# Sums of the softmax probabilities over four key tiles on GpSimd, one product with ones on TensorE

## The chip, the cores and the metric

One core of one Trainium2 chip runs the whole kernel. The metric is the time of one execution on the device in microseconds. All times of the trace are counted from the start of its span.

## What is computed

A pre-norm decoder block on x of shape (8, 512, 512) in float32, with three parts. Each adds to the running x:

1. Self-attention with one shared projection: `p = layernorm(x) @ Wv.T + bv`, 16 heads of 32, `softmax(p p^T / sqrt(32)) p`, then the output projection with Wo and bo.
2. Cross-attention to `ctx`, whose first 512 columns are keys and last 512 are values, with a bias per key and a mask by length: `softmax(q k^T / sqrt(32) + b + mask) v`.
3. A feed-forward part with 1536 hidden units: `silu(x Wg^T) * (x Wu^T)`, then Wd.

For this change only the softmax's denominator matters: for each of the 16 heads and 512 queries, the sum of `exp(score)` over 512 keys.

## The kernel before, in words

**Tiling.** The eight batches are done one after the other; a batch has self-attention (SA), then cross-attention (CA). A phase has four groups of four heads (`G`, `HG`). Scores are kept with keys on partitions, so a group has four key tiles of 128 keys (`kt`) and four heads (`j`), 16 units of 128 x 512 queries (`UNITS`). ScalarE writes `exp` of a unit to `probs[:, kt, j, :]`. `probs` holds one group; the next group overwrites it tile by tile.

**A group on the engines.** For each unit TensorE makes the scores once with queries on partitions (`maxima`, L701) for VectorE's row maxima (L1022), 23 steps ahead, and once with keys on partitions (`probs`, L720) for ScalarE's `exp` (L878). After each key tile TensorE multiplies the probabilities with the values (`values`, L741 in SA, L735 in CA). The denominators come from sums over partitions by a product with a 128 x 32 matrix of ones (L762). To spare TensorE half of them, GpSimd first adds key tile 0 to tile 1 and tile 2 to tile 3 (L1140), each as two instructions over two heads, 128 x 1024 elements. I call the two instructions of a key tile a pair. TensorE then accumulates two products of four matmuls in one bank of `work`: one over tile 1, the other over tile 3.

**What follows.** In SA, VectorE takes the reciprocals (L1036), GpSimd multiplies them with the attention's output (`divide`, L1148), ScalarE copies the quotient to half precision (L894) and GpSimd makes its remainder (`fold`, L1152) for the output projection (L791). In CA, ScalarE copies the denominators (`den_copy`, L890), TensorE transposes them and the output (L771, L779), VectorE divides (L1052), and GpSimd adds the residual (`back_add`, L1161).

**The order of the work** is written out by hand as one list of steps, and every engine walks the whole list and does its own part of each step, strictly in that order. `attention_steps` (L157) makes it: step n issues unit n's `probs`, and after it the `values` of a key tile two steps behind, so those of key tiles 1, 2 and 3 of a group stand in steps 9, 13 and 17 counted from the group's first. `DENOM1, DENOM2 = 3, 10` are the steps of the next group in which the two products stand. The other work lies between: in SA step 53 the reciprocal deviation of a normalization (`rstd`, L1115 to L1124), in CA step 46 that of the next batch's first normalization, whose transposes on TensorE (L661) stand in step 49. The last group's products stand in the list behind the phase, `end`: in SA behind three pieces of the feed-forward (except in the first batch), in CA behind two of the projections (L674).

**Waits around the sums.** The semaphore `sums` counts GpSimd's sums. ScalarE may overwrite key tiles 0 and 2 when their sums are done, tiles 1 and 3 when the product that read them is (`denom_done`).

Of the kernel before, what the change touches and what calls it, by code (L numbers as in the profile page):

```python
# [14 lines left out]
P = 128  # L15
B, S, D, H = 8, 512, 512, 16
DH = D // H
T = S // P
KD = D // P
G = 4  # L20
# [16 lines left out]
USES = 2 * G  # L37
UNITS = T * HG
# [54 lines left out]
def work_units(step):  # L93

    kind = step[0]
    if kind in ("denom", "down"):
        return [step[:3]] if step[3][0] == 0 else []
    if kind in ("proj", "out_proj", "shift", "back_d", "back_o", "gate_up"):
        return [step]
    return []  # L100
# [56 lines left out]
def attention_steps(x, head, late, end):  # L157
# [4 lines left out]
    for n in range(-LEAD, G * UNITS + LAG + 1):  # L162
# [25 lines left out]
        if 0 <= g < G - 1:  # L188
            if r == DENOM1:
                out.append(("denom", x, g, (0,)))  # L190
            elif r == DENOM2:
                out.append(("denom", x, g, (1,)))
                if x == SA:

                    divides = {n + 1 + q * (2 if g == 0 else 1): ("divide", g, (q,)) for q in range(T)}
            elif x == CA and r == DENOM2 + 1:
                out.append(("den_copy", g))
            elif x == CA and r > DENOM2 + 2:
                out += ([("back_d", g)], [("back_r", g), ("back_o", g)], [("back_add", g)])[r - DENOM2 - 3]
# [20 lines left out]
def batch_steps(first, last):  # L220
# [15 lines left out]
    if first:  # L236
# [4 lines left out]
        + b[:3] + [[("denom", SA, 3, (0, 1)), ("divide", 3, (0, 1, 2, 3))]]  # L241
# [15 lines left out]
    if first:  # L257
# [5 lines left out]
        pr[:2] + [[("denom", CA, 3, (0, 1)), ("den_copy", 3)]] + pr[4:6] + [[("back_d", 3), ("back_r", 3)]]  # L263
# [23 lines left out]
def build(nc, x, ctx, ctx_kT, lens, wvT, bv, woT, bo, key_bias, wgT, wuT, wdT, positions, row_consts, out):  # L287
# [15 lines left out]
    with ExitStack() as es:  # L303
# [319 lines left out]
        def _(pe):  # L623
# [3 lines left out]
            def do(step, at, w):  # L627
                kind = step[0]

                def claim(key):  # L630

                    need(pe, work_free[w.bank(key)], w.free(key, at))
                    return work[:, w.bank(key), :]
# [113 lines left out]
                elif kind == "denom":  # L747

                    _, x_, g, parts = step  # L750
                    u = G * x_ + g
                    key = ("denom", x_, g)
                    bank = work[:, w.bank(key), :]
                    for half in parts:
                        if half == 0:
                            claim(key)
                        pe.wait_ge(sums, at.count(4 * USES, 4 * u + 2 + 2 * half))
                        slot = 1 + 2 * half
                        for i in range(HG):

                            summed = probs[:, slot, i, :] if x_ == CA else probs[:, slot, :, P * i:P * (i + 1)]
                            last = nc.tensor.matmul(bank[DH * i:DH * (i + 1), :], ones[:], summed,  # L762
                                                    start=half == 0, stop=half == 1)
                        last.then_inc(denom_done, 1)
# [65 lines left out]
        def _(act):  # L830
# [7 lines left out]
            def do(step, at, w):  # L838
# [27 lines left out]
                elif kind == "probs":  # L866
# [6 lines left out]
                    if kt % 2 == 0 and j % 2 == 0:  # L873
                        need(act, sums, at.count(4 * USES, 4 * (u - 1) + kt + j // 2 + 1))
                    elif kt % 2 and j == 0:
                        need(act, denom_done, at.count(2 * USES, 2 * (u - 1) + 1 + kt // 2))
# [8 lines left out]
                elif kind == "den_copy":  # L885
                    g = step[1]
                    key = ("denom", CA, g)
                    act.wait_ge(denom_done, at.count(2 * USES, 2 * (G + g + 1)))
# [36 lines left out]
        def _(dve):  # L925
# [27 lines left out]
            def do(step, at, w):  # L953
# [75 lines left out]
                elif kind == "divide":  # L1029
                    _, g, quarters = step  # L1030
                    bank = w.bank(("denom", SA, g))
                    if quarters[0] == 0:
                        need(dve, div_done, at.count(G, g))
                        dve.wait_ge(denom_done, at.count(2 * USES, 2 * (g + 1)))
# [58 lines left out]
        def _(pool):  # L1093
# [10 lines left out]
            def do(step, at, w):  # L1104
# [29 lines left out]
                elif kind == "values" and step[3] % 2:  # L1134
# [4 lines left out]
                    for j in (0, 2):  # L1139
                        nc.gpsimd.tensor_tensor(probs[:, kt, j:j + 2], probs[:, kt - 1, j:j + 2],  # L1140
                                                probs[:, kt, j:j + 2], ALU.add).then_inc(sums, 1)
# [60 lines left out]
```

## Time and profile before

| | |
|---|---|
| median of three runs | 2021.8 us (2017.35 to 2028.48) |
| the profiled execution's time | 2024.54 us |
| its span | 2022.8 us |
| TensorE, matmuls busy | 1748.5 us, 86% |
| VectorE busy | 1313.5 us, 65% |
| GpSimd busy | 943.5 us, 47% |
| ScalarE busy | 856.9 us, 42% |
| mean granted TensorE clock | 0.971 of full speed |

### The profile page before, as it was taken

How to read it: one execution, taken by the hardware profiler on the slowest of the kernel's cores; microseconds unless marked ns; L12 is line 12 of the kernel's file. 1: busy time of each engine (PE TensorE's matmuls, PEld its weight loads, DVE VectorE, ACT ScalarE, POOL GpSimd, SP SyncE). 2: the span in 40 equal slices, each digit the busy share in tenths (PEclk: the TensorE clock that was granted, in tenths of full speed). 3: DMA queues.
4: the chain of work that ended last, by engine and by line, in shares of the span. 5: the costliest groups of instructions: out<-in, count | busy, mean ns of one | idle time of the engine just before them, and what ended most of it. 6: DMA issues, size and time to landing. Idle time of an engine off the chain costs nothing. (4 is left out here: it accounts for less than half of the span.)

```text
span 2022.8 us, 34424 instructions
## 1 busy us (share of the span) xinstructions
PE 1748.5 (86%) x13632; PEld 848.3 (42%) x13632; DVE 1313.5 (65%) x2275; ACT 856.9 (42%) x1743; POOL 943.5 (47%) x738
## 2 busy tenths in 40 slices
PE   3776988899888988889888898989988898888979
PEld 2231253533535244352544425344353533535246
DVE  4656657675675756667576775767567675676733
ACT  1361725435263443625335262443525444262532
POOL 1271734636255353745437273472735636274442
PEclk9696999999999999999999999999999999999989
DMA  4432140210512004120221204021040210411000
GB/s 144 129 103 72 32 126 22 52 35 2 131 31 51 22 22 120 37 51 6 62 81 41 52 1 126 17 51 41 2 131 17 52 35 2 115 42 38 14 1 22
DMA packets 96914, 107.84 MB, mean 53 GB/s; under 512 B 13625, under 2 KB 75449, under 8 KB 95697
## 3 DMA queue, kind: packets, MB, share of 16 engines
q1 hardware_dynamic: 96754, 105.64, 19.5%
q8 instruction: 108, 1.77, 0.4%
q14 instruction: 52, 0.43, 0.1%
HBM read 46.58 MB, written 8.41 MB: 27 GB/s over the span
## 5 line engine op out<-in xcount | busy, mean ns | idle before, releaser
L1140 POOL TENSOR_TENSOR probs<-probs 128x1024 f32<-128x1024 f32 x256 | 603.2, 2378 | 540.4 <-PE attn L741 270.2
L1022 DVE TENSOR_REDUCE negmax<-score_a 128x1 f32<-128x512 f32 x1024 | 660.3, 684 | 193.6 <-PE score_a L701 190.4
L878 ACT ACTIVATE probs<-score_b 128x512 f32<-128x512 f32 x1024 | 565.7, 596 | 338.8 <-PE score_b L720 331.5
L701 PE MATMUL score_a<-k_stack,q_stack 99*128 99x512 f16 (+1 forms) x1024 | 395.9, 398 | 105.7 <-DVE negmax L1022 66.9
L720 PE MATMUL score_b<-q_stack,k_stack 100*128 100x512 f16 (+1 forms) x1024 | 339.6, 385 | 9.7 <-ACT probs L878 9.5
L701 PEld LDWEIGHTS score_a<-k_stack,q_stack 99*128 99x128 f16 (+1 forms) x1024 | 99.2, 97 | 434.8 <-DVE negmax L1022 360.4
L1167 POOL TENSOR_TENSOR hid<-hraw,hid 128x256 f16<-128x256 f32 x192 | 128.0, 671 | 220.5 <-ACT hid L913 220.5
L805 PE MATMUL work<-x3T,wg 128*128 128x256 f16 x1536 | 202.1, 275 | 17.9 <-issue 11.7
L822 PE MATMUL work<-wd,hid 128*128 128x512 f16 x768 | 195.2, 381 | 7.9 <-DVE res L1087 7.9
L805 PE MATMUL work<-x3T,wu 128*128 128x256 f16 x1536 | 201.0, 274 | 0.0
L1076 DVE SCALAR_TENSOR_TENSOR th<-th,work 128x256 f32<-128x256 f32 x192 | 80.3, 418 | 151.7 <-ACT th L907 151.5
L907 ACT ACTIVATE th<-work 128x256 f32<-128x256 f32 x192 | 73.6, 384 | 229.0 <-PE work L805 229.0
L805 PEld LDWEIGHTS work<-x3T,wg 128*128 128x128 f16 x1536 | 147.4, 98 | 50.6 <-issue 14.9
L805 PEld LDWEIGHTS work<-x3T,wu 128*128 128x128 f16 x1536 | 151.3, 99 | 18.3
L741 PE MATMUL attn<-probs,v_self 128*32 128x128 f32 x4096 | 141.7, 280 | 14.3 <-ACT probs L878 13.5
L735 PE MATMUL attn<-probs,v_ctx 128*32 128x512 f32 x1024 | 136.4, 605 | 13.6 <-ACT probs L878 13.5
L762 PE MATMUL work<-probs,ones 128*32 128x512 f32 x1024 | 136.2, 614 | 10.0 <-POOL probs L1140 8.0
L720 PEld LDWEIGHTS score_b<-q_stack,k_stack 100*128 100x128 f16 (+1 forms) x1024 | 97.0, 99 | 110.9 <-ACT probs L878 60.3
L741 PEld LDWEIGHTS attn<-probs,v_self 128*32 128x32 f32 x4096 | 106.1, 111 | 60.7 <-ACT probs L878 32.6
L1036 DVE RECIPROCAL den<-work 128x128 f32<-128x128 f32 x128 | 115.6, 930 | 22.8 <-PE work L762 22.8
L661 PE MATMUL score_a<-ident,xn 128*128 128x128 f32 x384 | 63.4, 293 | 58.4 <-DVE xn L988 33.6
L822 PEld LDWEIGHTS work<-wd,hid 128*128 128x128 f16 x768 | 74.3, 98 | 94.2 <-DVE res L1087 10.6
(77 smaller groups left out, 1455.8 us busy)
## 6 DMA issues: line engine op xcount, KB each, us to landing
k_stack<-pqT SPq DMA_DIRECT2D x96, 128.0 KB
q_stack<-pqT SPq DMA_DIRECT2D x96, 128.0 KB, 2.4
q_stack<-actT SPq DMA_DIRECT2D x192, 64.0 KB, 2.0
k_stack<-pqT SPq DMA_DIRECT2D x96, 96.0 KB
xin<-in_x SPq DMA_DIRECT2D x32, 256.0 KB, 9.4
res<-in_x SPq DMA_DIRECT2D x8, 1024.0 KB, 5.8
v_ctx<-in_ctx SPq DMA_DIRECT2D x8, 1024.0 KB, 8.6
keyT<-in_ctx_kT SPq DMA_DIRECT2D x32, 256.0 KB, 2.7
```

The source lines that it names most:

```text
L701: nc.tensor.matmul(score_a[:, n % 2, :], q_stack[0:K_MAX[x_], g, j, P * t:P * (t + 1)], k_stack[0:K_MAX[x_], g, j, :], start=True, stop=Tr ...
L720: nc.tensor.matmul(score_b[:, n % 3, :], k_stack[0:rows, g, j, P * kt:P * (kt + 1)], q_stack[0:rows, g, j, :], start=True, stop=True).then ...
L735: last = nc.tensor.matmul(attn[DH * j:DH * (j + 1), :], v[:, kt, DH * h:DH * (h + 1)], probs[:, kt, j, :], start=kt == 0, stop=kt == T - 1)
L741: last = nc.tensor.matmul(attn[DH * i:DH * (i + 1), P * j:P * (j + 1)], v[:, kt, DH * h:DH * (h + 1)], probs[:, kt, j, P * i:P * (i + 1)], ...
L762: last = nc.tensor.matmul(bank[DH * i:DH * (i + 1), :], ones[:], summed, start=half == 0, stop=half == 1)
L805: last = nc.tensor.matmul(bank[:, HALF * half:HALF * (half + 1)], wt[:, k, P * m:P * (m + 1)], x3T[:, a, k, :], start=k == 0 and a == 0, s ...
L822: last = nc.tensor.matmul(bank, hid[:, a, m, P * tt:P * (tt + 1)], wd[:, m, :], start=m == 0 and a == 0, stop=m == MH - 1 and a == 1)
L878: nc.scalar.activation(probs[:, kt, j, :], score_b[:, n % 3, :], ACT.Exp, scale=(1.0 / (SP_ * SP_ * DH ** 0.5), 1.0 / CA_SCORE)[x_]).then_ ...
L1022: nc.vector.tensor_reduce(negmax[:, g % 2, T * j + t:T * j + t + 1], score_a[:, n % 2, :], AX_X, ALU.max, negate=True).then_inc(max_done, 1)
L1036: last = nc.vector.reciprocal(den[:, P * q:P * (q + 1)], work[:, bank, P * q:P * (q + 1)])
L1140: nc.gpsimd.tensor_tensor(probs[:, kt, j:j + 2], probs[:, kt - 1, j:j + 2], probs[:, kt, j:j + 2], ALU.add).then_inc(sums, 1)
L1167: nc.gpsimd.tensor_tensor(hid[:, 1, m, :], hraw[:, m % 2, :], hid[:, 0, m, :], ALU.subtract).then_inc(hid_lo, 1)
```

## The change

GpSimd adds key tile 0 to 1, that sum to tile 2, and that to tile 3: three pairs for a group instead of two, each pair after the `values` of its tile, and with a wait for the sum before it. TensorE makes one product with ones over tile 3, in step 10 of the next group (or in the `end`), instead of two in steps 3 and 10. ScalarE may overwrite tiles 0 to 2 when the sum that read them is done, and tile 3 when the product is.

```diff
+SUMS = 2 * (T - 1)
...
-            if r == DENOM1:
-                out.append(("denom", x, g, (0,)))
-            elif r == DENOM2:
-                out.append(("denom", x, g, (1,)))
+            if r == DENOM2:
+                out.append(("denom", x, g))
...
-        + b[:3] + [[("denom", SA, 3, (0, 1)), ("divide", 3, (0, 1, 2, 3))]]
+        + b[:3] + [[("denom", SA, 3), ("divide", 3, (0, 1, 2, 3))]]
...
-        pr[:2] + [[("denom", CA, 3, (0, 1)), ("den_copy", 3)]] + pr[4:6] + [[("back_d", 3), ("back_r", 3)]]
+        pr[:2] + [[("denom", CA, 3), ("den_copy", 3)]] + pr[4:6] + [[("back_d", 3), ("back_r", 3)]]
...
-                    for half in parts:
-                        if half == 0:
-                            claim(key)
-                        pe.wait_ge(sums, at.count(4 * USES, 4 * u + 2 + 2 * half))
-                        slot = 1 + 2 * half
-                        for i in range(HG):
-
-                            summed = probs[:, slot, i, :] if x_ == CA else probs[:, slot, :, P * i:P * (i + 1)]
-                            last = nc.tensor.matmul(bank[DH * i:DH * (i + 1), :], ones[:], summed,
-                                                    start=half == 0, stop=half == 1)
-                        last.then_inc(denom_done, 1)
+                    claim(step)
+                    pe.wait_ge(sums, at.count(SUMS * USES, SUMS * (u + 1)))
+                    for i in range(HG):
+                        summed = probs[:, T - 1, i, :] if x_ == CA else probs[:, T - 1, :, P * i:P * (i + 1)]
+                        last = nc.tensor.matmul(bank[DH * i:DH * (i + 1), :], ones[:], summed, start=True, stop=True)
+                    last.then_inc(denom_done, 1)
...
-                    if kt % 2 == 0 and j % 2 == 0:
-                        need(act, sums, at.count(4 * USES, 4 * (u - 1) + kt + j // 2 + 1))
-                    elif kt % 2 and j == 0:
-                        need(act, denom_done, at.count(2 * USES, 2 * (u - 1) + 1 + kt // 2))
+                    if kt < T - 1 and j % 2 == 0:
+                        need(act, sums, at.count(SUMS * USES, SUMS * (u - 1) + 2 * kt + j // 2 + 1))
+                    elif kt == T - 1 and j == 0:
+                        need(act, denom_done, at.count(USES, u))
...
-                elif kind == "values" and step[3] % 2:
+                elif kind == "values" and step[3] > 0:
 
                     _, x_, g, kt = step
                     u = G * x_ + g
                     pool.wait_ge(values_done, at.count(USES * T, T * u + kt + 1))
                     for j in (0, 2):
+                        if kt > 1:
+                            pool.wait_ge(sums, at.count(SUMS * USES, SUMS * u + 2 * (kt - 2) + j // 2 + 1))
                         nc.gpsimd.tensor_tensor(probs[:, kt, j:j + 2], probs[:, kt - 1, j:j + 2],
                                                 probs[:, kt, j:j + 2], ALU.add).then_inc(sums, 1)
```

The other edits only fit `work_units`, `den_copy` and `divide` to one count of `denom_done` for a group.

## Rows read from the trace of the kernel before

**Rows 1.** Windows, SA and CA of one batch: start:end, us, busy us by engine, clock.
```profile
core 0: us, PE busy (x) PEld busy (x) DVE busy (x) ACT busy (x) POOL busy (x), PEclk, DMA share, GB/s
1046.69:1108.98 62.29, 56.26 (x667) 27.13 (x666) 44.74 (x68) 36.79 (x72) 44.73 (x26) 0.97 0.15 38
...
1165.48:1220.65 55.17, 51.56 (x311) 16.56 (x310) 35.64 (x58) 34.10 (x66) 42.67 (x21) 1.00 0.01 2
```
**Rows 2.** The page's groups: the sums, the products with ones; busy us, mean ns.
```profile
L1140 POOL TENSOR_TENSOR probs<-probs 128x1024 f32<-128x1024 f32 x256 | 603.2, 2378 | 540.4 <-PE attn L741 270.2
...
L762 PE MATMUL work<-probs,ones 128*32 128x512 f32 x1024 | 136.2, 614 | 10.0 <-POOL probs L1140 8.0
```
**Rows 3.** Timeline of TensorE in SA: start, us, line, operation, count.
```profile
1049.31 1.08 PE L741 MATMUL attn<-probs,v_self 128*32 128x128 f32 x32
...
1052.46 1.08 PE L741 MATMUL attn<-probs,v_self 128*32 128x128 f32 x32
...
1054.45 1.06 PE L762 MATMUL work<-probs,ones 128*32 128x512 f32 x8
...
1056.42 1.08 PE L741 MATMUL attn<-probs,v_self 128*32 128x128 f32 x32
```
**Rows 4.** Timeline of GpSimd in SA, same columns, then its idle time before.
```profile
1046.69 4.91 POOL L1140 TENSOR_TENSOR probs<-probs 128x1024 f32<-128x1024 f32 x2 [17.69 <-PE attn L741]
...
1060.78 4.67 POOL L1140 TENSOR_TENSOR probs<-probs 128x1024 f32<-128x1024 f32 x2 [2.44 <-PE attn L741]
...
1073.63 1.26 POOL L1148 TENSOR_TENSOR attn_div<-attn_raw,den 128x512 f32<-128x512 f32 x1
1075.63 1.15 POOL L1152 TENSOR_TENSOR actT<-attn_div,actT 128x512 f16<-128x512 f32 x1 [0.74 <-ACT actT L894]
1078.21 4.66 POOL L1140 TENSOR_TENSOR probs<-probs 128x1024 f32<-128x1024 f32 x2 [1.43 <-PE attn L741]
...
1092.78 0.19 POOL L1115 TENSOR_TENSOR rs<-mv,powers 128x1 f32<-128x1 f32 x1
...
1094.41 1.21 POOL L1152 TENSOR_TENSOR actT<-attn_div,actT 128x512 f16<-128x512 f32 x1 [0.39 <-ACT actT L894]
...
1104.31 4.67 POOL L1140 TENSOR_TENSOR probs<-probs 128x1024 f32<-128x1024 f32 x2
```
**Rows 5.** Timeline of ScalarE and TensorE in SA and behind it.
```profile
1074.92 0.63 ACT L894 ACTIVATE actT<-attn_div 128x512 f16<-128x512 f32 x1 [0.42 <-POOL attn_div L1148]
...
1082.78 1.08 PE L741 MATMUL attn<-probs,v_self 128*32 128x128 f32 x32 [0.66 <-ACT probs L878]
...
1112.50 2.76 PE L791 MATMUL work<-wo,actT 128*128 128x512 f16 x12 [1.31 <-DVE hraw L1080]
```
**Rows 6.** Timeline of GpSimd in CA.
```profile
1165.48 4.66 POOL L1140 TENSOR_TENSOR probs<-probs 128x1024 f32<-128x1024 f32 x2 [24.39 <-PE attn L735]
...
1198.43 0.20 POOL L1115 TENSOR_TENSOR rs<-mv,powers 128x4 f32<-128x4 f32 x1
...
1199.70 1.27 POOL L1161 TENSOR_TENSOR res<-res,attn_div 128x512 f32<-128x512 f32 x1
1200.92 5.06 POOL L1140 TENSOR_TENSOR probs<-probs 128x1024 f32<-128x1024 f32 x2
...
1216.00 4.65 POOL L1140 TENSOR_TENSOR probs<-probs 128x1024 f32<-128x1024 f32 x2
```
**Rows 7.** Timeline of TensorE in CA and behind it.
```profile
1201.40 0.63 PE L661 MATMUL score_a<-ident,xn 128*128 128x128 f32 x4 [1.02 <-DVE xn L988]
...
1221.11 1.92 PE L762 MATMUL work<-probs,ones 128*32 128x512 f32 x16
```
**Rows 8.** First batch, end of SA: TensorE's timeline, one window's granted clock.
```profile
149.81 1.94 PE L762 MATMUL work<-probs,ones 128*32 128x512 f32 x8 [4.05 <-POOL probs L1140]
...
151.68 3.19 PE L791 MATMUL work<-wo,actT 128*128 128x512 f16 x12
...
160.47 5.28 PE L791 MATMUL work<-wo,actT 128*128 128x512 f16 x12 [5.17 <-POOL actT L1152]
...
150.00:152.00 2.00, 2.00 (x9) 0.14 (x4) 0.00 (x0) 0.00 (x0) 1.84 (x5) 0.50 0.00 0
```

More of the change, by code:

```diff
@@ L95, in work_units @@
     kind = step[0]
-    if kind in ("denom", "down"):
+    if kind == "down":
         return [step[:3]] if step[3][0] == 0 else []
-    if kind in ("proj", "out_proj", "shift", "back_d", "back_o", "gate_up"):
+    if kind in ("denom", "proj", "out_proj", "shift", "back_d", "back_o", "gate_up"):
         return [step]
@@ L747, in do @@
                 elif kind == "denom":
-                    _, x_, g, parts = step
+                    _, x_, g = step
                     u = G * x_ + g
-                    key = ("denom", x_, g)
-                    bank = work[:, w.bank(key), :]
-                    for half in parts:
-                        if half == 0:
-                            claim(key)
-                        pe.wait_ge(sums, at.count(4 * USES, 4 * u + 2 + 2 * half))
-                        slot = 1 + 2 * half
-                        for i in range(HG):
-                            summed = probs[:, slot, i, :] if x_ == CA else probs[:, slot, :, P * i:P * (i + 1)]
-                            last = nc.tensor.matmul(bank[DH * i:DH * (i + 1), :], ones[:], summed,
-                                                    start=half == 0, stop=half == 1)
-                        last.then_inc(denom_done, 1)
+                    bank = work[:, w.bank(step), :]
+                    claim(step)
[4 more added lines that the diff above has]
+                    last.then_inc(denom_done, 1)
                 elif kind == "back_d":
@@ L887, in do @@
                     key = ("denom", CA, g)
-                    act.wait_ge(denom_done, at.count(2 * USES, 2 * (G + g + 1)))
+                    act.wait_ge(denom_done, at.count(USES, G + g + 1))
                     need(act, back_d, at.count(G, g))
@@ L1033, in do @@
                         need(dve, div_done, at.count(G, g))
-                        dve.wait_ge(denom_done, at.count(2 * USES, 2 * (g + 1)))
+                        dve.wait_ge(denom_done, at.count(USES, g + 1))
                     for q in quarters:
```

## The prediction

> **What bounds the kernel now.** I read the groups of the page first, then cut one batch of the loop (the fifth, from 1046 us on) into windows, and then read each engine's timeline inside it. The eight batches repeat one pattern of 241 us, so one is read closely and the others are compared with it.
>
> In the windows [rows 1] the reader is to see that TensorE is the busiest engine of both attention phases: 56.26 of 62.29 us in the self-attention window (first sum of probabilities to the end of the last), 51.56 of 55.17 us in the cross-attention one. GpSimd is busy for 44.73 and 42.67 us there, so it has 17.6 and 12.5 us to spare. That spare time is what the change spends. The groups [rows 2] give the prices: one sum is 2378 ns in the mean, two of them (a pair, one key tile) 4.68 us in most of [rows 4, 6], and 4.68 is used below; the products with ones keep TensorE 136.2 us in all.
>
> **What TensorE gains.** Each group loses 4 of its 8 matmuls with ones. The trace shows what a product of four costs in place [rows 3]: the key tile from 1049.31 to 1052.46 holds none and takes 3.15 us, the next one, from 1052.46 to 1056.42, holds one and takes 3.96. So a product is worth 0.8 us, not its 1.06 us of busy time, because VectorE's maxima catch up beside it. In a group whose two products stand back to back (the last of a phase, 1.92 us [rows 7]) one of them goes, 1.92 - 1.06 = 0.86 us. A batch has six of the first kind and two of the second, 6.5 us, and eight batches 52 us. This is the whole gain, if nothing takes it back.
>
> **What GpSimd loses.** A group has three pairs instead of two: one more of 4.68 us, four more in a phase, 18.7 us. GpSimd's busy time of the window becomes 63.4 us where 62.29 were there, and 61.4 where 55.17 were [rows 1]. It cannot fit: even without a single wait GpSimd ends 1.1 us late in the first and 6.2 us late in the second. The added wait before each sum is for the sum two instructions earlier on GpSimd itself, which has ended by then; I cost it at nothing, and at most the 0.2 us by which a first pair is longer (4.91 us [rows 4]). The semaphore arithmetic costs nothing, the numbers of waits on ScalarE stay.
>
> The queue of GpSimd is strictly in order, so I walk it, pair by pair, from the first sum on.
>
> Self-attention [rows 4, 5]. Group 0's three pairs end at 1046.69 + 4.91 + 2 x 4.68 = 1060.96; the next group's first pair began at 1060.78 before, so already there is no gap left. Group 1's three end at 1075.0, where the divide began at 1073.63 before: the divide ends at 1076.3. ScalarE stands in its own queue before the copy of that quotient (it began at 1074.92, after 0.42 us of wait); now it begins at 1076.3, and the exponentials behind it, and with them the values product of group 2, come 0.65 us later than before. Here the products saved so far are spent. Group 2: first pair at 1078.21 + 0.65 = 1078.9 to 1083.5; the second waits for its values product (1082.78 + 0.65, and 1.2 us until its sum starts) and runs 1084.6 to 1089.3; divide to 1090.6, third pair to 1095.2, the reciprocal deviation (1092.78 to 1094.02 before, 1.24 us) to 1096.5 and the fold to 1097.6. Group 3: two pairs to 1107.0, divide to 1108.3, third pair to 1113.0, against 1108.98 before. Behind that pair stand the fold, the reciprocal deviation and a hidden tile on GpSimd, on which VectorE and through it TensorE's output projection at 1112.50 already waited (1.31 us on VectorE [rows 5]). So the end of the phase moves by 4.0 us, and the half product saved before it brings nothing.
>
> Cross-attention [rows 6, 7], in the times of before. Group 0's pairs end at 1165.48 + 3 x 4.68 = 1179.5. Group 1: two pairs to 1188.9, the addition of the residual (1.27) to 1190.2, third to 1194.8. Group 2: two pairs to 1204.2. **Only then** comes the reciprocal deviation of the next batch's normalization, which ran from 1198.43 before and let the next instruction begin at 1199.70: it ends at 1205.5. TensorE's transposes at 1201.40 came 1.7 us after it and had already waited 1.02 us for VectorE; they stand in TensorE's order in front of everything else and now come at 1207.2. That is 5.8 us, the largest single loss, and it is a wait for GpSimd's queue, not for its sums. Group 3 starts from its values product, 5.8 us later, at 1214.4: two pairs to 1223.8, the addition to 1225.1, third pair to 1229.8. The product with ones, which began at 1221.11 and ended at 1223.0, ends at 1230.8: 7.8 us late, the half product included. The projections, the copies and the loads of the next batch follow from there, so nothing behind gives it back.
>
> **The sum.** Seven batches at 4.0 us in self-attention; the first batch has no feed-forward pieces before its last product, which already waited 4.05 us for the sum [rows 8], so the queue only grows there: 2 us. Eight cross-attentions at 7.8 us (the last has no normalization in the queue, but GpSimd is full throughout; I take the same). 7 x 4.0 + 2 + 8 x 7.8 = 92 us. The 52 us of products are inside this: where GpSimd sets the time, they only make TensorE wait earlier.
>
> **TensorE's clock.** The granted clock was 0.50 (1.2 GHz) in the window behind the 4.05 us wait of the first batch, and the output projection there took 3.19 us [rows 8] against 2.76 us at 1112.50 [rows 5]: 0.43 us for one stall. The change makes two stalls of several us in a batch. I take 0.43 for each of 16, 7 us; the bounds are 0 and, if as much as the 2.5 us by which the slowest of these projections (5.28 us, at 160.47 [rows 8]) exceeded the others is lost each time, 40 us. The Trainium skill (TensorE: Matmul & The Clock Gate, "HAM oscillation — how this bites in real kernels") has idle gaps between bursts of matmuls bring the low clock back; by that rule alone each stall is followed by a slow stretch, which is the rival C below, and the row of the first batch agrees.
>
> Together 99 us: 2024.5 + 99 = 2124 us for the profiled execution, which lay 2.7 us above the median of the three runs shown; against that median 2121 us.
>
> **What VectorE and GpSimd do to each other.** The pair at 1200.92 took 5.06 us beside VectorE's normalization [rows 6], 0.38 more than the others. If all 64 added pairs met that, it would be 24 us; if none, 0. The new pairs lie beside maxima and exponentials like the old, so I take 0. The Trainium skill (GPSIMD Engine Reference, "Key points") says that GpSimd shares its SBUF interfaces with VectorE, with contention from VectorE's instructions in a 2-port mode or with two SBUF inputs; by it the figure of 24 us is the worst case, and the one longer pair agrees.
>
> **Rivals.**
> A (forecast): the queue walk above. Chance 0.78, 2100 to 2150 us.
> B: only the missing time of GpSimd counts, without the waits stacked in its queue: 8 x (1.1 + 6.2) = 58 us, less 0.86 us of product after each of eight cross-attentions: +51, about 2073 us. For it: the walk is exact to some 0.5 us per step at best, and ScalarE has slack. Against: the reciprocal deviation stands behind two pairs in the written order. Chance 0.10.
> C: the slow clock follows every stall and stretches what is bound by TensorE: 92 + 40 = 132 us, 2155 us; with the longer pairs a little more. Chance 0.07.
> D, the other side: the sums are late but nobody needs them in time, and TensorE keeps its gain, 52 us, 1970 us. The place that decides it is ScalarE's third key tile and the product in step 10 of the next group, where the sums are due; the point is a pair that costs less than 12.5 / 4 = 3.1 us in cross-attention and 17.6 / 4 = 4.4 us in self-attention. No pair in the walk took less than 4.65 us [rows 6]. Chance 0.02.
> E: the product removed was hidden already and GpSimd catches up in the ends of the phases, so that both cancel: about 2022 us. Chance 0.03.
>
> **How the numbers follow.** About 0.5% (10 us) is what a measurement of this kernel can tell from no change. Only D is faster (0.02), E is within (0.03), A, B and C are slower (0.95). The time is A's, 2121 us. The range takes in A with its bounds, B's value and most of C: 2072 to 2156 us.
>
> **What the profile after would show.** The sums: 384 instead of 256, still 2.3 to 2.4 us each, in GpSimd's windows with almost no gap; TensorE's products with ones 512 instead of 1024. A's marks: a wait of 5 to 7 us of TensorE before the transposes in cross-attention, put down to VectorE and behind it to GpSimd; a wait of some 4 to 6 us before the last product of each cross-attention, put down to GpSimd; ScalarE waiting longer for the quotients; a batch of about 253 us instead of 241. B would show the wait before the last product but the transposes hardly later. C would show a granted clock of 0.5 behind each stall. I am wrong if a batch stays near 241 us, or if the sums get slower than 2.5 us each.

## The result

The changed kernel takes 2164.57 us (median of 4 runs, 2152.53 to 2166.86), the kernel before 2022.67 (4 runs): ratio 1.0689, 95% interval 1.0639 to 1.0739. The forecast was 2121 us in a range of 2072 to 2156. The direction came as forecast, and so did the delay in GpSimd's queue. The size did not, and the time lies outside the range. The profiled executions are 2166.4 and 2024.54 us, 141.9 us apart, where the sum had 99. The mean granted clock fell from 0.971 to 0.931.

The page's groups of the changed kernel, and two of TensorE's waits (us in total, times, longest in us):

```profile
L1137 POOL TENSOR_TENSOR probs<-probs 128x1024 f32<-128x1024 f32 x384 | 904.8, 2390 | 464.8 <-PE attn L734 237.5
...
L756 PE MATMUL work<-probs,ones 128*32 128x512 f32 x512 | 86.0, 748 | 56.8 <-POOL probs L1137 56.7
```
```profile
PE score_a L660 <- DVE xn L983: 80.2, 35, 5.7
PE work L756 <- POOL probs L1137: 56.7, 40, 7.5
```

Against [rows 2] the sums went from 256 to 384 at the same price, 2.39 us for 2.38. The products halved in number, but one matmul of them rose from 614 to 748 ns: many now run at the low clock. Then the two phases of the fifth batch (its first sum is at 1116.37 us here, at 1046.69 before), the same windows as [rows 1]:

```profile
core 0: us, PE busy (x) PEld busy (x) DVE busy (x) ACT busy (x) POOL busy (x), PEclk, DMA share, GB/s
1116.37:1186.01 69.64, 57.07 (x644) 27.55 (x642) 47.49 (x69) 37.20 (x74) 63.85 (x34) 0.93 0.12 34
1243.91:1309.86 65.95, 52.76 (x288) 17.69 (x286) 36.12 (x60) 33.93 (x66) 60.84 (x29) 0.92 0.01 1
```

GpSimd is busy for 63.85 and 60.84 us, as the prediction worked out (63.4 and 61.4). Its window is 7.4 us longer in self-attention and 10.8 in cross-attention. TensorE is not busy for less time, though it makes fewer matmuls, and the clock stands at 0.93 and 0.92. GpSimd's timeline follows the walk closely at first. The rows are from self-attention (to 1150.27) and then from cross-attention:

```profile
1116.37 28.03 POOL L1137 TENSOR_TENSOR probs<-probs 128x1024 f32<-128x1024 f32 x12 [17.69 <-PE attn L740]
1144.37 1.26 POOL L1145 TENSOR_TENSOR attn_div<-attn_raw,den 128x512 f32<-128x512 f32 x1
...
1150.27 4.66 POOL L1137 TENSOR_TENSOR probs<-probs 128x1024 f32<-128x1024 f32 x2 [2.75 <-PE attn L740]
...
1282.19 0.19 POOL L1110 TENSOR_TENSOR rs<-mv,powers 128x4 f32<-128x4 f32 x1
...
1294.73 9.30 POOL L1137 TENSOR_TENSOR probs<-probs 128x1024 f32<-128x1024 f32 x4 [5.03 <-PE attn L734]
```

The first six pairs of sums are one block of 28.03 us (28.3 in the walk), and the divide begins 28.0 us behind the first sum. From there on GpSimd is later than in the walk: group 2 begins at 33.9 us, where the walk had 32.2 (1078.9 less 1046.69). In cross-attention the deviation begins 38.3 us behind the first sum (38.7 in the walk), but the last group starts at 50.8 us instead of 48.9 (1214.4 less 1165.48).

What lies in between is TensorE's timeline, and the granted clock beside it:

```profile
1146.84 0.61 PE L700 MATMUL score_a<-k_stack,q_stack 96*128 96x512 f16 x1 [3.53 <-DVE negmax L1017]
1147.23 1.06 PE L719 MATMUL score_b<-q_stack,k_stack 97*128 97x512 f16 x2
1148.23 1.94 PE L740 MATMUL attn<-probs,v_self 128*32 128x128 f32 x32
...
1169.71 0.73 PE L660 MATMUL score_a<-ident,xn 128*128 128x128 f32 x4 [2.01 <-DVE xn L983]
...
1170.79 1.93 PE L756 MATMUL work<-probs,ones 128*32 128x512 f32 x8
...
1189.52 4.29 PE L784 MATMUL work<-wo,actT 128*128 128x512 f16 x12 [2.31 <-DVE hraw L1075]
...
1285.15 1.09 PE L660 MATMUL score_a<-ident,xn 128*128 128x128 f32 x4 [5.67 <-DVE xn L983]
...
1289.51 1.94 PE L734 MATMUL attn<-probs,v_ctx 128*32 128x512 f32 x8
...
1310.01 1.94 PE L756 MATMUL work<-probs,ones 128*32 128x512 f32 x8 [2.74 <-POOL probs L1137]
```
```profile
1147.00:1149.00 2.00, 2.00 (x19) 0.88 (x21) 1.52 (x3) 1.03 (x2) 0.52 (x1) 0.50 0.42 131
1149.00:1151.00 2.00, 2.00 (x30) 0.95 (x26) 0.00 (x0) 0.05 (x2) 0.73 (x1) 0.50 0.04 8
1151.00:1153.00 2.00, 2.00 (x10) 0.34 (x7) 0.10 (x1) 0.60 (x1) 2.00 (x2) 0.50 0.00 0
...
1171.00:1175.00 4.00, 3.94 (x44) 1.13 (x37) 2.52 (x4) 2.26 (x6) 3.07 (x2) 0.68 0.00 0
...
1190.00:1194.00 4.00, 4.00 (x13) 1.75 (x12) 3.37 (x5) 0.00 (x0) 0.70 (x1) 0.57 0.00 0
...
1289.00:1291.00 2.00, 2.00 (x10) 0.20 (x8) 2.00 (x3) 1.33 (x3) 0.70 (x1) 0.50 0.00 0
...
1310.00:1312.00 2.00, 1.99 (x9) 0.34 (x10) 0.00 (x0) 0.00 (x0) 0.00 (x0) 0.51 0.00 0
```

The reader is to see five low stretches (granted clock near 0.50) in one batch, each behind a wait of TensorE (3.53, 2.01, 2.31, 5.67 and 2.74 us). A values or a ones product takes 1.94 us there instead of 1.06 to 1.08, and the output projection 4.29 instead of 2.76 [rows 5]. The wait ahead of the transposes is 5.67 us, as forecast (5 to 7). The wait ahead of the last product of cross-attention is 2.74 us, not the 4 to 6 forecast. The low clock behind each stall is the mark that the prediction gave to its rival C: it is the work behind the waits that was priced too low.

Two low stretches were there before the change. One lies between this batch and the next (0.57 from 1265 to 1269 us). The other stands in the middle of self-attention, and its product with ones took 1.94 us then already. The kernel before:

```profile
1076.10 0.39 PE L701 MATMUL score_a<-k_stack,q_stack 96*128 96x512 f16 x1 [1.79 <-DVE negmax L1022]
...
1078.79 1.94 PE L762 MATMUL work<-probs,ones 128*32 128x512 f32 x8
```
```profile
1077.00:1081.00 4.00, 4.00 (x44) 1.33 (x38) 0.82 (x3) 1.48 (x3) 2.79 (x2) 0.57 0.15 56
```

The prediction did not have this wait in the middle of self-attention at all; the change lengthens it to 3.53 us. Ahead of the maxima that TensorE waits for there, VectorE makes the low half of a group's keys. The rows are of the kernel before, then of the changed one:

```profile
1073.62 1.82 DVE L1067 SCALAR_TENSOR_TENSOR pqT<-keyT,pqT 128x512 f16<-128x512 f32 x1 [0.57 <-ACT pqT L902]
```
```profile
1142.61 3.57 DVE L1062 SCALAR_TENSOR_TENSOR pqT<-keyT,pqT 128x512 f16<-128x512 f32 x1 [0.57 <-ACT pqT L897]
...
1157.41 1.49 DVE L1062 SCALAR_TENSOR_TENSOR pqT<-keyT,pqT 128x512 f16<-128x512 f32 x1
```
```profile
1156.01 2.35 POOL L1137 TENSOR_TENSOR probs<-probs 128x1024 f32<-128x1024 f32 x1 [1.07 <-PE attn L740]
1158.31 2.81 POOL L1137 TENSOR_TENSOR probs<-probs 128x1024 f32<-128x1024 f32 x1
```

Beside an idle GpSimd this instruction takes 0.62 us (at 1085.35 us of the kernel before). In the middle of self-attention it ends 0.5 us after GpSimd's divide in both kernels (1075.44 after 1074.89, 1146.18 after 1145.63). The one at 1157.41 us ends 0.5 us after the first sum of a pair (1158.90 after 1158.36), and the second sum of that pair takes 2.81 us instead of 2.35. So beside GpSimd's work this instruction ends just behind one of GpSimd's. The Trainium skill (SBUF — State Buffer, "Who interferes with whom") says that a VectorE instruction with two SBUF inputs contends with a GpSimd instruction that reads SBUF; of VectorE's 2-port modes it says that whoever issues first gets the shared ports "for the whole instruction" and the other blocks. The rows agree with a block, here for a form with two inputs. At 1142.61 it spanned the rest of the last sum and the whole divide, more than one instruction.

Added up over all batches, a phase being the time from its first sum to the end of its last in GpSimd's timeline (the start and the end of the run are in the line of cross-attention's end). The forecast's 7.8 us for a cross-attention are the end of its last product; its last sum ends 9.15 us late in the walk (1229.8 less 1220.65), and the stretch behind is 1.35 us shorter, so the forecast is split here in that way:

| stretch | forecast, us | measured, us |
|---|---|---|
| eight self-attention phases | 30 | 54.2 |
| eight cross-attention phases | 73.2 | 82.8 |
| self-attention's end to cross-attention | 0 | 8.6 |
| cross-attention's end to self-attention, start and end of the run | -10.8 | -3.8 |
| clock, forecast as a sum of its own | 7 | in the lines above |
| together (rounded) | 99 | 141.7 |

### The profile page after: what moved, and what is told of

Its sections match the earlier page's. It is cut to its first block and busy times, and to the rows that moved or that the text cites. A ratio compares the mean times of both kernels' runs of the same rounds, so it can differ in the third digit from the quotient of the medians.

```text
span 2164.5 us, 33735 instructions
## 1 busy us (share of the span) xinstructions
PE 1763.2 (81%) x13120; PEld 862.2 (40%) x13120; DVE 1330.6 (61%) x2275; ACT 853.1 (39%) x1743; POOL 1238.9 (57%) x866
## 5 line engine op out<-in xcount | busy, mean ns | idle before, releaser
L1137 POOL TENSOR_TENSOR probs<-probs 128x1024 f32<-128x1024 f32 x384 | 904.8, 2390 | 464.8 <-PE attn L734 237.5
L719 PE MATMUL score_b<-q_stack,k_stack 100*128 100x512 f16 (+1 forms) x1024 | 357.7, 404 | 11.3 <-ACT probs L873 11.1
L660 PE MATMUL score_a<-ident,xn 128*128 128x128 f32 x384 | 74.3, 330 | 104.7 <-DVE xn L983 80.2
L740 PE MATMUL attn<-probs,v_self 128*32 128x128 f32 x4096 | 146.6, 286 | 14.9 <-ACT probs L873 13.9
L734 PE MATMUL attn<-probs,v_ctx 128*32 128x512 f32 x1024 | 143.3, 633 | 17.1 <-ACT probs L873 17.0
L740 PEld LDWEIGHTS attn<-probs,v_self 128*32 128x32 f32 x4096 | 110.1, 114 | 62.3 <-issue 31.3
L844 ACT ACTIVATE actT<-score_a 128x512 f16<-128x512 f32 x64 | 38.2, 598 | 239.1 <-PE score_a L660 238.6
L756 PE MATMUL work<-probs,ones 128*32 128x512 f32 x512 | 86.0, 748 | 56.8 <-POOL probs L1137 56.7
```

Source lines behind the costliest of these rows:

```text
L719: nc.tensor.matmul(score_b[:, n % 3, :], k_stack[0:rows, g, j, P * kt:P * (kt + 1)], q_stack[0:rows, g, j, :], start=True, stop=True).then ...
L734: last = nc.tensor.matmul(attn[DH * j:DH * (j + 1), :], v[:, kt, DH * h:DH * (h + 1)], probs[:, kt, j, :], start=kt == 0, stop=kt == T - 1)
L740: last = nc.tensor.matmul(attn[DH * i:DH * (i + 1), P * j:P * (j + 1)], v[:, kt, DH * h:DH * (h + 1)], probs[:, kt, j, P * i:P * (i + 1)], ...
```

## The experiments

Three theories stand after the result. Q: GpSimd's queue makes the lateness, and the product saved is worth little. C: the low clock behind the stalls adds what is missing. P: the saved products are worth the 52 us forecast and are in the 142. Each time is a median, and each ratio is to the kernel before on the same chip; behind it stands its 95% interval. What a run gives back is taken from the median of the changed kernel, whose own runs lie 14 us apart; by the ratios e4, e5 and e6 give 25, 24 and 14 us where 31, 29 and 19 stand below.

**e1_one_product.** Only TensorE's half of the change; GpSimd's work as before:

```diff
-                        slot = 1 + 2 * half
+                        if half == 0:
+                            continue
...
+                            summed = ident[:].unsqueeze(1).broadcast_to([P, T, P])
+                            last = nc.tensor.matmul(..., ones[:], summed, start=True, stop=True)
-                        last.then_inc(denom_done, 1)
+                        last.then_inc(denom_done, 2)
```

> The kernel before with one product with ones for a group and GpSimd's two pairs as they were; the product reads a constant in place of the sums, so the output leaves the denominators out. Theory P (a product costs TensorE 0.8 us where it stands, 52 us in all): 1970 us, ratio to before 0.974. Rival (the removed product was hidden beside VectorE and ScalarE): 2015 to 2022 us, ratio above 0.995.

Measured: 2003.73 us, ratio 0.9923 (0.9894 to 0.9953), clock 0.961. This is neither of the two values: the products removed give 17 us, a third of the 52. A batch takes 238.9 us in the mean, where it takes 241.2 in the kernel before.

**e2_idle_pair.** GpSimd's half alone: the kernel before with a third pair of sums that nobody on TensorE needs.

```diff
+                elif kind == "values" and step[3] == 2:
+                    _, x_, g, kt = step
+                    pool.wait_ge(values_done, at.count(USES * T, T * (G * x_ + g) + kt + 1))
+                    for j in (0, 2):
+                        nc.gpsimd.tensor_tensor(probs[:, kt, j:j + 2], probs[:, kt, j:j + 2],
+                                                probs[:, kt, j:j + 2], ALU.add).then_inc(third, 1)
```

> The kernel before with both products, and a third pair of additions on GpSimd at key tile 2 (the tile plus itself, so the output counts that tile twice in the denominators) for which nobody but GpSimd's own next sum waits. Theory Q (GpSimd's in-order queue sets the time, its added 4.68 us per group is the whole change): as slow as the changed kernel or up to 20 us slower, 2155 to 2185 us, ratio 1.065 to 1.08. Rival R (the loss comes from the chain of dependences, sum after sum and the product behind all of them): under 2080 us, ratio below 1.03.

Measured: 2101.07 us, ratio 1.04 (1.0374 to 1.0426). It lies between the two windows and does not decide, since the added sum was too cheap: with one tile as both inputs an instruction took 1927 ns instead of 2374.

**e7_idle_pair_full.** The same with a second input from another tensor (`ident`, repeated), so that the price is the real one. In both kernels the added term gets into the denominators.

> The kernel before with a third pair on GpSimd that nobody waits for, as in e2, but with two different inputs (the tile plus a unit matrix, so the denominators are off), since a pair with one and the same input took 3.73 us in place of 4.68. Theory Q (GpSimd's time alone): 64 times 0.95 us more than e2's 2101 us, 2155 to 2175 us. Rival R (the chain of dependences makes the rest of the loss): 2100 to 2115 us.

Measured: 2143.84 us, ratio 1.0609 (1.0588 to 1.063), clock 0.947; an added sum took 2425 ns. GpSimd's four added pairs a phase, with both products kept and nothing moved on TensorE, give 123 of the 142 us. The time lies below Q's window and far above the rival's. So most of the loss comes from GpSimd's longer queue, with the low clock that it brings. Not all: the changed kernel with its product made twice (e3, next) has as many sums and matmuls as this one and takes 31 us more (2174.48). That part belongs to what e7 leaves out, the product's later place, the chain of sum after sum and ScalarE's other waits; no run divides it.

**e3_product_twice.** The changed kernel with its product made twice, so that it has as many as before.

```diff
-                        last = nc.tensor.matmul(..., ones[:], summed, start=True, stop=True)
+                        for k in range(2):
+                            last = nc.tensor.matmul(..., ones[:], summed, start=True, stop=True)
```

> The changed kernel, its product with ones made twice over in step 10. Theory Q (TensorE only waits for GpSimd, so its saved product is worth little): 2165 to 2185 us, ratio 1.07 to 1.08. Rival (TensorE still keeps its gain of 52 us beside a larger loss): 2205 to 2220 us, ratio 1.09 to 1.10.

Measured: 2174.48 us, ratio 1.0762 (1.0737 to 1.0787), clock 0.943 instead of 0.931. Giving back every product saved costs 10 us (15 by the two ratios), so that is all they were worth in this kernel, as Q expects. P is out.

**e4_filled_stalls.** The changed kernel with matmuls of no use ahead of three of its stalls:

```diff
+                    if t == 0 and ln < 3 and (at.reg is not None or at.off >= 0):
+                        fill(bank, 20 if ln == 1 else 8)
...
+                        if x_ == CA and g == G - 1:
+                            fill(bank, 10)
```

> The changed kernel with matmuls on constants in three of TensorE's waits: 20 ahead of the first transposes of cross-attention (4.3 us of a wait of 5.7), 10 ahead of the last product of cross-attention (2.2 of 2.7), 8 ahead of the first transposes of self-attention (1.7 of 2.0). Theory C (the low clock behind the stalls makes up the part of the loss that the queue walk lacks, 45 us): the granted clock stays near 1.0 behind them and 20 to 35 us come back, 2130 to 2145 us, ratio 1.053 to 1.061. Rival (the clock is a mark of the stalls and costs little, 7 us): 2155 to 2165 us, ratio 1.065 to 1.07.

Measured: 2134.01 us, ratio 1.0566 (1.0534 to 1.0598), clock 0.958. TensorE, the busiest engine, has 284 matmuls more, and the kernel is 31 us faster. The filler before the transposes, and the transposes:

```profile
1515.71 4.49 PE L656 MATMUL score_a<-wv 128*128 128x512 f16 x20
1521.37 0.66 PE L667 MATMUL score_a<-ident,xn 128*128 128x128 f32 x4 [1.17 <-DVE xn L992]
...
1524.94 1.06 PE L741 MATMUL attn<-probs,v_ctx 128*32 128x512 f32 x8
```
```profile
1520.00:1524.00 4.00, 1.34 (x8) 0.66 (x8) 4.00 (x3) 1.57 (x3) 4.00 (x3) 1.00 0.00 0
1524.00:1528.00 4.00, 3.96 (x26) 1.52 (x30) 3.37 (x5) 3.15 (x7) 2.03 (x1) 1.00 0.00 0
```

The data come no sooner, but the granted clock stays at 1.00, the transposes take 0.66 us instead of 1.09 and the values product behind them 1.06 instead of 1.94. This cross-attention phase takes 63.66 us, as do four others within 0.03, 8.5 more than before; the walk, which knew no clock, had 9.15 for this stretch. Two phases took 65.23 and 66.32 us: there the filler did not hold the clock (0.50 in windows behind the transposes). So the clock cost some 31 us of the changed kernel's time. Whether it makes the whole of the 42 us that the forecast lacks, the run does not show, as two of the five low stretches had no filler.

**e5_deviation_first.** The changed kernel; GpSimd makes the pair of key tile 2 of cross-attention's group 2 behind the deviation of the next batch's normalization.

```diff
+                if step[:4] == ("values", CA, 2, 2) and not (at.reg is None and at.off == B - 1):
+                    held.append((step, at, w))
+                    return
+                do_now(step, at, w)
+                if held and step[0] == "rstd" and step[1] == 1:
+                    do_now(*held.pop())
```

> The changed kernel, GpSimd's pair for key tile 2 of cross-attention's third group done behind the reciprocal deviation instead of ahead of it, in seven batches; every engine does the same work. Theory Q (that pair in front of the deviation keeps TensorE's transposes waiting, and GpSimd stands idle for 5.0 us right after): 4.7 us a batch and the slow clock behind the wait come back, 33 to 45 us, 2120 to 2132 us, ratio 1.048 to 1.055. Rival T (GpSimd's total work sets the time, order or not): 10 us at most, above 2155 us.

Measured: 2135.96 us, ratio 1.0568 (1.0541 to 1.0594), clock 0.937: this gives back 29 us, short of the 33 to 45 and far over the rival's 10. Order alone, with the same work on every engine, is worth a fifth of the loss. The transposes still wait:

```profile
1263.28 0.63 PE L660 MATMUL score_a<-ident,xn 128*128 128x128 f32 x4 [2.14 <-DVE xn L983]
1265.77 1.09 PE L660 MATMUL score_a<-ident,xn 128*128 128x128 f32 x4 [1.42 <-DVE xn L983]
```
```profile
1265.00:1269.00 4.00, 3.23 (x14) 1.20 (x14) 4.00 (x4) 2.10 (x5) 4.00 (x3) 0.50 0.00 0
```

Two shorter waits, 2.14 and 1.42 us, are still followed by the low clock. That can be where the missing part went; it was not measured.

**e6_key_one_input.** The changed kernel with the keys' low half made from one input; it leaves the keys' remainder out of the scores.

```diff
-                    nc.vector.scalar_tensor_tensor(pqT[:, 1, g, :], keyT[:], SP_, pqT[:, 0, g, :],
-                                                   ALU.mult, ALU.subtract).then_inc(key_lo, 1)
+                    nc.vector.tensor_scalar(pqT[:, 1, g, :], keyT[:], 0.0, None, ALU.mult).then_inc(key_lo, 1)
```

> The changed kernel, VectorE's remainder of the keys made by an instruction that reads one input from SBUF instead of two; the output leaves that remainder out. Theory V (an instruction of VectorE with two inputs from SBUF stands still while GpSimd runs; it took 3.57 us in the second group of self-attention, 0.62 where GpSimd is idle): it takes 0.7 us at most everywhere, TensorE's wait of 3.53 us for the maxima falls under 2.3, and 0.7 to 1.5 us a batch come back, 2152 to 2160 us. Rival (the long instruction only waits where there is nothing to do): unchanged, 2163 to 2167 us.

Measured: 2145.34 us, ratio 1.0619 (1.0597 to 1.0641), clock 0.939: this gives back 19 us, more than the 5 to 13 of the theory. The theory expected at most 0.7 us for the instruction and less than 2.3 us for TensorE's wait. Neither came, as the row shows; the wait is 3.28 us:

```profile
1130.14 3.31 DVE L1062 TENSOR_SCALAR pqT<-keyT 128x512 f16<-128x512 f32 x1 [0.57 <-ACT pqT L897]
```
```profile
1137.00:1139.00 2.00, 2.00 (x19) 0.41 (x12) 0.00 (x0) 0.60 (x1) 1.52 (x1) 0.84 0.03 8
...
1155.00:1159.00 4.00, 2.94 (x28) 1.20 (x32) 2.56 (x4) 2.08 (x5) 4.00 (x3) 1.00 0.07 19
1159.00:1163.00 4.00, 4.00 (x50) 1.96 (x46) 3.17 (x5) 2.18 (x5) 4.00 (x3) 1.00 0.28 66
```

One input instead of two did not free the instruction. It was held at the same place, 3.31 us for 3.57. The maxima came 0.26 us sooner, the full clock returned earlier (0.84 in the window that answers to 1149.2 to 1151.2 of the changed kernel, where 0.50 was granted), and the second low stretch of the phase is gone: 1.00, where the windows from 1167 to 1175 had 0.89 and 0.68. The phase is 2.9 us shorter, 66.72 for 69.64. How that divides between 0.26 us here, up to a microsecond at a later key group (0.35 us for 1.49) and the clock was not measured.

**e9_all_three.** The edits of e4, e5 and e6 together in the changed kernel.

> The changed kernel with three edits at once: the filler products ahead of the three stalls, the pair of key tile 2 of cross-attention's group 2 behind the deviation, and the keys' remainder from one input (it leaves the remainder of the keys out). Alone they gave back 31, 29 and 19 us. If the three are separate losses, they add: 2164.5 - 79 = 2086, range 2076 to 2096. If they are three faces of the same stretches (the late deviation is what lets the clock fall that the filler holds up, and the late key remainder sets off the next low stretch), they overlap: 2100 to 2125, a granted clock near 0.96 and a cross-attention phase of 60 to 61 us. What is left over the kernel before is then GpSimd's longer queue itself.

Measured: 2106.4 us, ratio 1.04 (1.0367 to 1.0432), clock 0.956. Alone they gave 79 us, together 58: they overlap, and are in part faces of the same low stretches. In the profiled executions the self-attention phases show it too: 36 us less in the three runs alone, 22 in this one. Self-attention takes 66.4 us in most batches, 4.1 over before, and the walk had 4.0. Cross-attention takes 61.3, 6.2 over before. Of the 84 us that remain, 32 stand in the self-attention phases, 51 in the cross-attention phases and 13 behind self-attention, less 12 between the batches. Behind self-attention the projection still follows a wait, at the low clock:

```profile
1151.57 5.30 PE L793 MATMUL work<-wo,actT 128*128 128x512 f16 x12 [2.31 <-DVE hraw L1083]
```

**e10_one_product_keep, e11_one_product_end, e12_one_product_both.** Why were the products worth only 17 us in e1, where nothing else was changed? The rows are of e1's cross-attention, then of e10. In e1's cross-attention, and in e10 behind self-attention (with e10's own windows), TensorE loses a product of 1.06 us just ahead of a wait:

```profile
1194.31 1.09 PE L659 MATMUL score_a<-ident,xn 128*128 128x128 f32 x4 [1.43 <-DVE xn L988]
```
```profile
1095.95 1.07 PE L763 MATMUL work<-ident,ones 128*32 128x512 f32 x8
1098.97 4.45 PE L792 MATMUL work<-wo,actT 128*128 128x512 f16 x12 [1.96 <-DVE hraw L1083]
```
```profile
1096.00:1100.00 4.00, 2.04 (x13) 0.58 (x13) 1.93 (x4) 0.69 (x2) 2.87 (x7) 0.93 0.00 0
1100.00:1104.00 4.00, 4.00 (x17) 1.89 (x15) 3.21 (x5) 0.10 (x1) 1.25 (x1) 0.64 0.00 0
```

In e1 the two places alternate from batch to batch: 57.9 us behind self-attention and then 54.15 in cross-attention, or 56.5 and 55.66. The three runs are e1 with two products of constants again at one place or at both. The edit of e12, beside e1's:

```diff
+            if r == DENOM1 and (x, g) == (CA, 2):
+                out.append(("denom", x, g, (0,)))
...
+                        if half == 0 and len(parts) == 2 and (x_, g) != (SA, G - 1):
+                            continue
```

> The kernel before with one product of constants for a group instead of two and GpSimd's work unchanged (the sums of the product are not the reference's), but cross-attention's group 2 keeps its first product. In the version without it that group's TensorE waited 1.4 us for normalized x, its clock fell to 0.77 and the stretch from the third group to the fourth was 16.4 us instead of 14.9. If lost TensorE work beside that wait is what ate the saving there, the kept product brings the 1.5 us of each batch back: 1994 to 2000, clock over 0.965. If the product's absence costs nothing there and the saving is small because the phase waits for the deviation's chain anyway: 2003 to 2008.

> The kernel before with one product of constants for a group instead of two and GpSimd's work unchanged (the sums of the product are not the reference's), but the last group of self-attention makes its product twice. With one product there, TensorE waits 1.96 us for the fold of that group instead of 1.31, the granted clock falls to 0.64 and the 12 output projections take 4.45 us instead of 2.76; the stretch from self-attention's end to cross-attention is 57.9 us instead of 56.5. If the clock that falls behind the lost TensorE work eats the saving, that stretch is 56.5 us again, the phase 0.9 us longer at most, and the time 1993 to 1999. If the clock falls there for another reason: 57.9 us stays and the time is 2003 to 2010.

> The kernel before with one product of constants for a group, GpSimd's work unchanged (the sums of the product are not the reference's), but with two products at two places: the last group of self-attention and cross-attention's group 2. Keeping one of these alone left every batch at 239.0 us: the low clock only went from one place to the other (57.9 and 54.15 us, or 56.5 and 55.6). If the two stretches are the only places where the granted clock falls for want of TensorE's work, the two kept together give 56.5 and 54.15 us, a batch of 237.5 us and 1992 to 1998. If a batch has to wait for something else and the clock only shows where, the batch stays at 239.0 us and the time at 2003 to 2008.

Measured: e10 2005.13 us (0.9909, 0.989 to 0.9928), e11 2006.0 us (0.9932, 0.9914 to 0.9951) and e12 1997.9 us (0.988, 0.9863 to 0.9896). The first two are misses for the theory that each place has its own loss. One kept product mended its own place and the other place paid: 57.9 us from self-attention's end on and 54.15 in cross-attention in e10, 56.5 and mostly 55.6 in e11, and nearly every batch 239.0 us in both. With both kept, 56.5 and 54.15 us and batches of 236.2 to 239.2, 237.4 in the mean: sixteen products more than e1 has, and 6 us faster, each on its own chip (the two intervals just touch). So the low clock is part of what a removed product costs. Why a batch pays at one place or at the other, and not at both, stays open.

**e8_first_groups.** Sums over four tiles and one product only in the first group of each phase, where GpSimd has just waited 17.69 and 24.39 us [rows 4, 6]; all other groups as before.

```diff
+def chained(u):
+    return u % G == 0
...
-                elif kind == "values" and step[3] % 2:
+                elif kind == "values" and (step[3] % 2 or step[3] and chained(G * step[1] + step[2])):
```

> The kernel before with three pairs and one product in the first group of each phase alone, where GpSimd has room (in self-attention it waited 2.05, 2.44 and 3.54 us around that group, with no divide in it), and two pairs and two products in the others. Theory Q: 0.8 us in self-attention and 0.5 in cross-attention, less 0.2 to 0.5 us of wait for the late sum, 0.5 to 1.0 us a batch: 2013 to 2018 us, ratio 0.995 to 0.998. Rival (any further pair costs): above 2025 us.

Measured: 2017.21 us (12 runs), before 2021.3 (17 runs), ratio 0.9983 (0.997 to 0.9996). Nothing of the result is left out here, and the kernel is 4 us faster than the one before. The interval reaches from 1 to 6 us; the gain is below the 0.5% that the prediction took as the least to be told from no change.

## Why the prediction was right, and where it was wrong

- **The product is worth 0.8 us in place, 52 us in all, "if nothing takes it back".** Wrong by a factor of three to five. In the kernel before (e1) they were worth 17 us, in the changed one (e3) 10. Two neighbouring key tiles gave a price for one product; they could not show what the product is worth elsewhere in the phase, nor that the clock falls where it is missing (e10 to e12). The forecast took little harm, since the sum went by the queue and not by these 52 us.
- **GpSimd has no room, and its queue is walked in order.** Right in its mechanism. The block of six pairs took 28.03 us (28.3), the transposes begin 41.2 us behind the first sum instead of 35.9, 5.3 us later (5.8), e7 shows 123 us from GpSimd's added work, the low clock that follows it included, and e5 shows 29 us from where the deviation stands. Where the low clock was relieved the phases came out near the walk: 66.4 less 62.3 us in e9 (4.0), 63.66 less 55.17 in e4 (9.15 to the last sum). The last cross-attention, taken at the same price, rose by 7.4 us (59.24 for 51.88). The first self-attention rose by 4.9 us (68.20 for 63.27), where 2 were taken.
- **"So the end of the phase moves by 4.0 us"** in self-attention: 7.4 in the fifth batch. This is the first step that failed. The walk moved only GpSimd's instructions and let TensorE and VectorE follow at their old durations. The held keys instruction (3.57 us for 1.82) and the low clock behind it put group 2 1.7 us behind the walk, and the end 3.3 us.
- **Contention between VectorE and GpSimd costed at 0.** The price was looked for in GpSimd's sums, which nearly kept theirs (2.39 us). It came as a VectorE instruction that ends just behind one of GpSimd's. The kernel before had it too, in two of the four such instructions of the fifth batch (1.82 and 1.56 us), and it was not read. What it cost in all, no run shows: in the middle of this self-attention the instruction is 1.75 us longer, and e6, which gave 19 us, left it held.
- **TensorE's clock: 7 us.** The term that was mis-sized, and the largest part of the 42 us missing as far as the runs show. It was priced at 0.43 us a stall, the least that the rows allowed, for two stalls a batch. The batch that was read closely held a product of 1.94 us at the low clock already. After the change there are five low stretches in it, and a values product alone loses 0.86 us in one (1.94 for 1.08), the output projection 1.53. Filling three places gave 31 us back (e4), so the bound of 40 us was the better estimate. Rival C, 132 us over before, had this mechanism, the nearest time (2155 us), and a chance of 0.07.
- **"The semaphore arithmetic costs nothing, the numbers of waits on ScalarE stay".** The second half is wrong by the diff: before, ScalarE waits six times a group for sums and products, afterwards seven times. No run isolates a cost of it. The 31 us between e7 and e3 are what it, the chain of sums and the moved product cost together.
- **The batch: 253 us forecast, 259.7 measured.** The range ended at 2156 us, so the measurement lies 9 us above it.

What stays open: how e6's 19 us and the 31 us between e7 and e3 divide, and what of e9's 84 us is still clock.

## What to carry to other kernels

Before moving work from a busy engine to one with spare time, walk the receiving engine's queue, and then read what else waits for it: here the delayed deviation was worth 29 us by itself, and a held VectorE instruction lengthened a wait of TensorE from 1.79 to 3.53 us. For every new wait of TensorE, look at the granted clock behind the waits that are already there (here it fell behind waits of 1.4 to 5.7 us), and price the work behind the new wait at the low clock's durations, not at one stall's smallest loss. A removed matmul beside such a wait may give little or nothing. Take the move only where the receiver is idle; in the first group of a phase it still gave only 4 us.

## What the runs showed of the hardware

- Matmuls of no use made a kernel faster: 31 us by 284 matmuls ahead of stalls (e4), 6 us by 16 products (e12 over e1). The Trainium skill (TensorE: Matmul & The Clock Gate, "HAM oscillation — how this bites in real kernels") describes kernels in which waits between bursts bring the low clock back each time; the five low stretches of a batch agree.
- VectorE's 128x512 instruction on the keys was held beside GpSimd's work for 3.57 us with two SBUF inputs (0.62 us free) and for 3.31 us with one (0.35 us when it began as a sum ended, e6). It ended 0.5 us (two inputs) or 0.3 us (one) behind the end of a GpSimd instruction, twice with GpSimd already in the next one (1158.90 us here, 1160.49 in e6).
- GpSimd's 128x1024 f32 addition took 1927 ns with one tile as both inputs (e2), 2374 to 2390 ns with two tiles.
